# Attention over sixteen maps: the first map's query projection in plain fp32, held loads, and two moved operations

### What does this kernel compute?

```python
# x (128, 128, 1024): maps, channels C, positions N; wq (32, 128); adj (128, 128) serves as wv and wt
x_q = einsum('dc,bcn->bnd', wq, x)
x_k = einsum('dc,bcn->bdn', wq, x)
attn = softmax(einsum('bnd,bdm->bnm', x_q, x_k), axis=-1)
attn = attn / (1e-9 + attn.sum(axis=1, keepdims=True))
x_r = einsum('bdn,bnm->bdm', einsum('dc,bcn->bdn', adj, x) + bv, attn)
t = batchnorm(einsum('dc,bcn->bdn', adj, x - x_r) + bt)     # gamma, beta, mean, var
out = layernorm(x + (x + relu(t)), axis=-1)
```

### What was edited?

The first map's queries come from one plain fp32 product per half of the unrounded x and weights, in place of three fp32r products of the rounded parts; map 0's rounding of x stays, for the values. The products of zeros go from 10 and 6 to 7 and 7. Maps 2 to 4 are loaded only after map 1 has landed. Half of the first score strip is issued ahead of the two constant products. Two operations on 128x1 vectors move from slots 1 and 2 to slots 6 and 7. In stage 1, the first wide pair of map 4 goes from the end of slot 5 to slot 6, behind that slot's scores and ahead of its weighted sum.

```diff
--- before.py
+++ after.py
@@ -232,7 +232,7 @@
 
         START_SLOTS = 2 * NB
 
-        WARM = (10, 6)
+        WARM = (7, 7)
 
         def values_home(b, half):
 
@@ -304,6 +304,8 @@
             sp.wait_ge(x_loaded[0], 16)
             for b in range(1, XSLOTS):
                 sp.dma_start(x_sb[:, b, :], x[b]).then_inc(x_loaded[b], 16)
+                if b == 1:
+                    sp.wait_ge(x_loaded[1], 16)
             for b in range(LAST):
                 if b >= 1 and b - 1 + XSLOTS < B:
                     load_next(b - 1)
@@ -743,12 +745,6 @@
                     split_q(0, 0, 1)
                 if t in (1, 2):
                     first_recip(t - 1)
-                if t == 1:
-                    dve.tensor_tensor(bn_diff[:, :], vec[:, BT:BT + 1], vec[:, MEAN:MEAN + 1],
-                                      ALU.subtract).then_inc(bn_chain, 1)
-                if t == 2:
-                    dve.wait_ge(bn_chain, 3)
-                    dve.tensor_tensor(bn_part[:, :], bn_diff[:, :], bn_scale[:, :], ALU.mult).then_inc(bn_chain, 1)
                 if t == 4:
                     first_recip(2)
                     first_recip(3)
@@ -757,7 +753,12 @@
                 if t == 6:
                     split_q(1, 0)
                     split_q(1, 1)
+                if t == 6:
+                    dve.tensor_tensor(bn_diff[:, :], vec[:, BT:BT + 1], vec[:, MEAN:MEAN + 1],
+                                      ALU.subtract).then_inc(bn_chain, 1)
                 if t == 7:
+                    dve.wait_ge(bn_chain, 3)
+                    dve.tensor_tensor(bn_part[:, :], bn_diff[:, :], bn_scale[:, :], ALU.mult).then_inc(bn_chain, 1)
                     first_recip(5)
                 if t == 8:
                     norm_shift()
@@ -841,14 +842,12 @@
             def project_first(h):
 
                 cols = HALVES[h]
-                o = turn_ps[0:REP, cols]
-                pe.wait_ge(wq_hi_done, 1)
-                pe.wait_ge(x_hi_done, h + 1)
-                pe.matmul(o, wq_hi[:, :], x_hi[:, 0, cols], start=True, stop=False)
-                pe.wait_ge(wq_lo_done, 1)
-                pe.matmul(o, wq_lo[:, :], x_hi[:, 0, cols], start=False, stop=False)
-                pe.wait_ge(first_x_lo_done, h + 1)
-                pe.matmul(o, wq_hi[:, :], x_lo[:, 0, cols], start=False, stop=True).then_inc(q_done, 1)
+                if h == 0:
+                    pe.wait_ge(weights_loaded, 16)
+                    pe.wait_ge(first_half_loaded, 16)
+                else:
+                    pe.wait_ge(x_loaded[0], 16)
+                pe.matmul(turn_ps[0:REP, cols], wq_sb[:, :], x_sb[:, 0, cols], start=True, stop=True).then_inc(q_done, 1)
 
             def keep_warm(products):
 
@@ -856,9 +855,9 @@
                 for _ in range(products):
                     pe.matmul(score_ps[:, 1, 0:P], zeros[:, :], zeros[:, :], start=True, stop=True)
 
-            def scores(b, k):
-                if k == 0 and b < PROJECTED:
-                    pe.wait_ge(q_split, 4 * b + (3 if b == 0 else 4))
+            def scores(b, k, halves=(0, 1)):
+                if k == 0 and 1 <= b < PROJECTED:
+                    pe.wait_ge(q_split, 4 * b + 4)
                 if k == 0 and b >= PROJECTED:
                     pe.wait_ge(q_arranged, b - PROJECTED + 1)
                     pe.wait_ge(queries_loaded[b % 2], 16 * QUERY_READS * ((b - PROJECTED) // 2 + 1))
@@ -868,10 +867,13 @@
 
                     pe.wait_ge(exp_done, NB * b + k - 1)
                 rows = q_side(b, 0)[:, k * P:(k + 1) * P]
-                for cols in HALVES:
-                    done = pe.matmul(score_ps[:, k % 2, cols], rows, q_side(b, 1)[:, cols],
+                for h in halves:
+                    if (b, k) == (0, 0):
+                        pe.wait_ge(q_split, h + 2)
+                    done = pe.matmul(score_ps[:, k % 2, HALVES[h]], rows, q_side(b, 1)[:, HALVES[h]],
                                      start=True, stop=True)
-                done.then_inc(scores_done, 1)
+                if halves[-1] == 1:
+                    done.then_inc(scores_done, 1)
 
             def values_and_adj(b, half):
 
@@ -981,6 +983,7 @@
             pe.wait_ge(adj_scaled_done, 1)
             pe.transpose(att_ps[:, 0, 0:C], adj_scaled[:, :], ident[:, :]).then_inc(const_mm, 1)
             keep_warm(WARM[1])
+            scores(0, 0, (0,))
 
             pe.wait_ge(neg_copied, 1)
             pe.wait_ge(bv_spread, 1)
@@ -988,7 +991,7 @@
             pe.matmul(att_ps[:, 1, C:2 * C], bv_cols[:, :], adj_sT_neg[:, :], start=True,
                       stop=True).then_inc(const_mm, 1)
             for t in range(START_SLOTS):
-                scores(t // NB, t % NB)
+                scores(t // NB, t % NB, (1,) if t == 0 else (0, 1))
                 if t == 1:
                     values_and_adj(0, 0)
                 if t == 2:
@@ -1046,7 +1049,11 @@
                         attend(s, 3)
                         values_and_adj(2, 1)
                         continue
+                    if s == 1 and k == 6:
+                        values_adj_queries(s + 3, 0)
                     attend(s, k)
+                    if s == 1 and k == 5:
+                        continue
                     if s >= 2 and k == 0 and s + 2 < B:
                         values_adj_queries(s + 2, 3)
                     if k >= 5 and s + 3 < B:
```

### What does the profiler show before the change?

How to read it: one execution, slowest core, us unless ns; L and a number is a source line. 1 busy time by engine, 2 the same in 40 slices (tenths; PEclk the granted TensorE clock), 3 DMA queues, 4 the chain that set the end, 5 groups by cost and what they waited for, 6 DMA issues and landing times.

```text
span 366.8 us, 8389 instructions; the slowest of 8 cores (365.4 to 366.8 us)
## 1 busy us (share of the span) xinstructions
PE 353.7 (96%) x2759; PEld 337.9 (92%) x2759; DVE 284.1 (77%) x565; ACT 239.1 (65%) x378; POOL 160.0 (44%) x143
## 2 busy tenths in 40 slices
PE   7899999999999999999999999999999999999990
PEld 6699999999999999999999999999999999999990
DVE  2977976678878887787878888787888878898664
ACT  5687677766667586766758586676858666575410
POOL 1525515643555534355553434555443445331541
PEclk9999999999999999999999999999999999999996
DMA  3600014064463726546461555547264553622112
GB/s 83 218 4 2 1 56 145 31 193 122 176 145 144 167 94 189 152 151 144 171 172 68 183 158 170 119 168 177 80 191 134 181 108 127 162 117 58 60 59 115
DMA packets 28412, 45.78 MB, mean 125 GB/s; under 512 B 3152, under 2 KB 20560, under 8 KB 28368
## 3 DMA queue, kind: packets, MB, share of 16 engines
q1 hardware_dynamic: 28224, 44.97, 40.9%
q10 hardware_dynamic: 144, 0.26, 0.2%
HBM read 26.08 MB, written 19.14 MB: 123 GB/s over the span
## 4 chain that ended last, share of the span: by engine, by line
PE 87%; DMA 3%; DVE 2%; issue 2%; POOL 2%; ACT 1%; DVEq 0%; POOLq 0%; SPq 0%; ACTq 0%
PE att_ps L917 58%; PE score_ps L872 15%; PE turn_ps L906 4%; PE turn_ps L908 4%; PE turn_ps L907 4%; DMA x_sb<-x 3%; POOL x_lo L352 1%; DVE neg_max L622 1%; POOL vt L359 1%; DVE queries L601 0%; DVE last_stats L721 0%; ACT probs L491 0%; PE turn_ps L891 0%; PE turn_ps L892 0%; PE turn_ps L890 0%
## 5 line engine op out<-in xcount | busy, mean ns | idle before, releaser
L917 PEld LDWEIGHTS att_ps<-values,probs 128*128 128x128 f32 x2048 | 247.7, 191 | 12.2 <-issue 1.9
L917 PE MATMUL att_ps<-values,probs 128*128 128x129 f32 x2048 | 249.4, 274 | 1.1 <-POOL values L366 0.8
L491 ACT ACTIVATE probs<-score_ps,neg_max 128x1024 f32<-128x1024 f32 x128 | 142.6, 1114 | 97.9 <-DVE neg_max L622 97.6
L622 DVE TENSOR_REDUCE neg_max<-score_ps 128x1 f32<-128x1024 f32 x128 | 155.8, 1218 | 29.3 <-PE score_ps L872 27.8
L872 PE MATMUL score_ps<-queries 96*128 96x512 f32 x256 | 86.1, 419 | 0.9 <-ACT probs L491 0.9
L382 POOL TENSOR_TENSOR y_sb<-y_sb,x_sb 128x1024 f32<-128x1024 f32 x15 | 35.6, 2375 | 83.5 <-ACT y_sb L501 82.9
L352 POOL TENSOR_TENSOR x_lo<-x_sb,x_hi 128x1024 fp32r<-128x1024 f32 x15 | 35.4, 2363 | 64.8 <-ACT x_hi L450 64.6
L359 POOL TENSOR_TENSOR vt<-vt,value_bias 128x512 f32<-128x512 f32 x32 | 40.8, 1275 | 11.4 <-ACT vt L461 11.4
L674 DVE SCALAR_TENSOR_TENSOR pre<-att_ps,col_inv,vt 128x128 f32<-128x128 f32 x128 | 37.6, 345 | 6.1 <-DVE col_inv L665 2.6
L872 PEld LDWEIGHTS score_ps<-queries 96*128 96x128 f32 x256 | 40.0, 190 | 1.8 <-issue 1.3
L375 POOL TENSOR_TENSOR values<-vt,values 128x256 f32<-128x256 f32 (+1 forms) x45 | 33.6, 760 | 6.2 <-DVE values L655 6.2
(11 more groups left out here) (89 smaller groups left out, 208.4 us busy)
## 6 DMA issues: line engine op xcount, KB each, us to landing
x_sb<-x SPq DMA_DIRECT2D x15, 512.0 KB, 4.0
out<-y_sb SPq DMA_DIRECT2D x15, 512.0 KB, 2.7
shuffle<-squares SPq DMA_DIRECT2D x14, 512.0 KB, 4.4
shuffled<-shuffle SPq DMA_DIRECT2D x56, 128.0 KB, 3.1
q_stage<-q_shuffle SPq DMA_DIRECT2D x39, 128.0 KB, 4.2
queries<-q_shuffle SPq DMA_DIRECT2D x39, 128.0 KB, 4.0
q_shuffle<-q_parts SPq DMA_DIRECT2D x13, 256.0 KB, 2.1
x_sb<-x SPq DMA_DIRECT2D x2, 256.0 KB, 3.8
```

The lines of the kernel that those rows point to most:

```text
L491: act.activation(to, score, ACT.Exp, bias=neg_max[:, p, k:k + 1], accum_out=row_sum[:, p, k:k + 1]).then_inc(exp_done, 1)
L622: dve.tensor_reduce(neg_max[:, b % 2, k:k + 1], score_ps[:, k % 2, :], AX.X, ALU.max, negate=True).then_inc(max_done, 1)
L917: done = pe.matmul(att_ps[:, (b * NO + g) % 2, at:at + VW], probs[:, b % 2, i, j * P:(j + 1) * P], values[:, b % 2, i, :], start=(i == 0 a ...
```

### What were the times without the change?

| | |
|---|---|
| median of 3 runs | 368.15 us (lowest 367.85) |
| profiled execution | 368.31 us, span of its slowest core 366.8 us |
| TensorE busy | 353.7 us (96%) |
| VectorE / ScalarE / GpSimd busy | 284.1 / 239.1 / 160.0 us |
| granted TensorE clock | 0.991 to 0.994 on the eight cores |
| ScalarE starts on: x half 0, weights, x half 1 | 4.41, 5.67, 6.35 us |
| GpSimd starts on map 1's x | 12.34 us |

### What was predicted before the run?

TensorE, busy for 96% of the span, was taken to bound the kernel. From 368.15 us, minus 0.4 (start), minus 0.45 (wide pair), plus 0.5 (vector) gave 367.8 us, range 366.7 to 369.0.

### What happened to the run time?

The kernel needs nearly the same time, 0.38% more.

| | before | after |
|---|---|---|
| median | 368.0 us (4 runs) | 369.45 us (369.12 to 369.66, 4 runs) |
| ratio | | 1.0038, 95% interval 1.0025 to 1.0052 |
| profiled execution | 368.31 us | 369.52 us |
| span of the slowest core | 366.8 us (core 6) | 368.0 us (core 0) |
| TensorE busy, slowest core | 353.7 us | 354.9 us |

The loss is small and clear of the measurement's uncertainty. The forecast was 367.8 us, within 366.7 to 369.0. Three runs told here, at 421.88 us and 424.29 us (kernel before) and 403.66 us (the last experiment), fell in a slower state of the chip and are left out of every ratio.

A forecast was written before the change was run, and what follows sets the result against it.

The forecast's parts named there:

- The vector: VectorE's moved product, held inside GpSimd's 2.39 us subtraction, delays the maximum and what follows by 1.2 us; 0.5 us given back.
- the slack: On TensorE, behind the delayed maximum, exponential and copies: slack hides over half of the 1.2 us delay.
- The start: Up to the first weighted sum: bias add waits only for ScalarE's copy, itself 0.4 us later; sum at 17.4, 0.4 us gained.
- The low rate after a pause: At the fp32 projection, after about 1 us pause: halves cost 1.7 us each, constants about 0.8 us later, time 368.7 us.
- map 1's landing: At the start, with later loads held: map 1 lands about 2 us earlier, ending the bias add's wait for it.
- The wide pair: At map 4's first wide pair: a strip of scores ahead of it fills its 0.47 us wait; 0.45 us gained.

The follow-up runs named there:

- the last experiment: The changed kernel with the two vector operations back in slots 1 and 2 and ten and six products of zeros as before: 367.96 us, ratio 0.9996.

### Why was the prediction wrong?

**The main cause.** The kernel became slower because a product of two 128x1 vectors on VectorE was moved into a stretch where GpSimd subtracts for 2.4 us. It was held until GpSimd ended and took 1.26 us instead of 0.13. The row maximum behind it, its exponential and a copy of ScalarE came as much later, and TensorE reached the second half of map 1's value products 1.11 us later than before. With the vector operations put back alone the kernel took 368.31 us against 369.45; with that move alone made in the kernel before it took 369.26 against 368.21. Each time it is 1.1 us.

The rest of the change is worth almost nothing in the metric: with the vector operations back, 368.31 us is 0.1 us from the kernel before, inside the uncertainty. On the median core of an execution the same kernel is 0.3 us shorter than the kernel before (365.6 against 365.9), and the slowest core is 0.2 us longer (366.8 against 366.6). So the wide pair's gain is there, and a slow start on the latest core takes it away again.

**The vector: mechanism right, size wrong.** The prediction said that the product would be held as the subtraction had been, that the maximum would come 1.2 us later, and that TensorE's slack would hide over half, leaving 0.5 us. The delay was 1.2 us, and the step that failed is the slack: little of the delay was hidden. By the starts on TensorE, between the first value product and the next scores the stretch grew by 0.19 us (1.74 to 1.93), from there to the scores after them by 0.57 (1.80 to 2.37), and from those to the second value product by 0.35 (0.56 to 0.91): 1.11 us. The first part is the vector subtraction, which now stands ahead of another maximum; with only the product moved one slot later, 0.18 us of the 1.11 were left (4.27 us against 4.09 with both put back). The other two, 0.92 us, are the held product: first TensorE waits for the exponential, then for ScalarE's copy, which sits behind that exponential in ScalarE's order, so what the first wait had not taken of the delay was met at the second. The term was 1.1 us, not 0.5.

**The start: the step that failed in sign.** The prediction had the first weighted sum 0.4 us earlier: the held loads would free GpSimd's bias add from its wait for map 1, and ScalarE's copy ahead of it would come only 0.4 us later. On the slowest core the sum came 0.45 us later. The bias add waited for map 1 before, and then only for ScalarE's copy. But the copy came 1.11 us later (15.15 instead of 14.04). Most of the missing part is the rate of TensorE. The seven products of zeros ended at 4.74 us, TensorE stood still for 0.78 us until the weights landed, and the four fp32 instructions of the projection took 3.70 us. 1.88 us is what they take at best, so they ran at half the rate, which is the lower of the clock's two levels (1.2 GHz) against the upper (2.4 GHz). In three profiled kernels with seven products of zeros, eight cores paused for 0.78 to 1.06 us. On the five that then took 3.70 us the constant products start at 11.09 to 12.03 us, on the three that took 1.93 us at 10.13 to 10.34: the lower rate costs 0.75 us or more. With ten products of zeros, and so no pause, the four instructions took 1.88 to 2.7 us on all sixteen cores profiled. The low rate after a pause was the prediction's stated way to be not faster, with 0.8 us for it and 1.7 us for each half (1.85 measured); its 368.7 us does not follow from 367.8 + 0.8, which is 368.6. It was left out of the sum, and happened on two of eight cores. The kernel's time is that of its slowest core, and those two have the longest spans (368.0 and 367.8 us, the others 366.0 to 367.0).

The Trainium skill's page "TensorE: Matmul & The Clock Gate", section "What's actually happening", says that a gate lets through half of the clock's pulses until the engine has been busy. The traces agree: 3.70 us against 1.88 for the same four instructions.

**The prediction also took map 1's landing from the slowest core alone.** In the kernel before, GpSimd starts on map 1 at 12.34 us there, but at 8.89 to 11.39 on the other seven, and five of these had a wait of only 0.16 or 0.17 us ahead of the sum. In the kernel with the vector move alone, where no load is held, GpSimd starts on map 1 at 8.73 to 10.99 us and the sum waits 0.16 or 0.17 us on all eight cores. So the wait of 0.82 us belonged to one core of one execution, and what the held loads gained was not measured by itself. In the changed kernel GpSimd had ended map 1 and stood still for 3.08 us before the bias add on the slowest core, so an earlier landing was time that nobody used.

**The wide pair: right.** 0.45 us was forecast. The stretch from the pair to the last transpose is 0.41 us shorter on the slowest core (294.80 to 294.39), since a strip of scores that had to be computed anyway now fills a wait of 0.47 us. With the vector move alone in the kernel before, the wait was still 0.47 us and the stretch 294.80 to 294.91 us on the eight cores; so the pair's gain is its own.

**The sum.** The forecast was -0.4 - 0.45 + 0.5 from 368.15 us. Measured between the slowest cores it is +0.45 at the first weighted sum, +1.11 for the vector, +0.07 up to the pair and -0.41 behind it: +1.22 us of span, and 1.45 us in the medians. The +0.07 belongs to the vector move as well: that stretch is 31.78 to 31.82 us with the move alone, and 31.70 to 31.77 without.

**What stays open.** With the vector back and the products of zeros as before the kernel took 367.96 us against 368.01. The median core gained 0.3 us of the wide pair's 0.4, the slowest core almost nothing (366.3 against 366.5). Whether the fp32 product, the half strip ahead of the constant products, which waits up to 0.50 us for VectorE, or the spread of the loads holds the slowest core back is not shown.

### What carries over to other kernels?

Before a small VectorE operation with two SBUF inputs is moved to "where it does not matter", look at what GpSimd runs at that moment: a 128x1 operation can cost the rest of a 2.4 us one, and it holds the whole queue behind it. When an operation in a chain slips, price it at each later point where the chains meet, in the order of each engine, and not by the slack of the first. For a kernel timed by its slowest of eight cores, read the cores with the latest loads too: a pause that only they have can set the time. And read a wait on all cores, and in a second execution where there is one, before it is counted as a gain: here one core of eight had the 0.82 us.

### What was unexpected in the hardware?

A VectorE tensor_tensor with two SBUF inputs that started inside GpSimd's subtraction ended with it, to 0.02 us, on all eight cores of the changed kernel and of the one with the vector move alone. The kernel before shows it without any experiment. On core 2, where map 1 had landed early, GpSimd ran its subtraction from 10.07 to 12.45 us, and the vector subtraction at 14.48 took 0.14 us:

```profile
14.48 0.14 DVE L747 TENSOR_TENSOR bn_diff<-weights_sb 128x1 f32<-128x1 f32 x1
...
10.07 2.38 POOL L352 TENSOR_TENSOR x_lo<-x_sb,x_hi 128x1024 fp32r<-128x1024 f32 x1
```

On the slowest core of the same execution, where GpSimd's one ended at 15.90 us, it took 0.98 us and ended at 15.92; on two others, where GpSimd ended at 14.94 and 14.77 us, it took 0.65 and 0.47 and ended at 14.96 and 14.78. Being at the same time as a GpSimd operation is not enough to be held. With the product moved one slot later, it and GpSimd's next operation started within 0.02 us of each other: on one core the product was held (0.41 us), on seven it was not (0.15). Operations with one SBUF input were not held: a reciprocal inside GpSimd's subtraction took 0.15 us (at 29.04, in the kernel with the product one slot later), a maximum from PSUM its usual 1.2. The Trainium skill's page "SBUF — State Buffer", section "Who interferes with whom", states that a VectorE instruction with two SBUF inputs contends with a GpSimd instruction that reads SBUF, and its section "SBUF: two separate sides" that the one that starts later is fully blocked. These runs agree: 1.26 us against 0.13, ending within 0.02 us of GpSimd.

The profile's clock column does not show the lower level of the clock at the start. In the slices of the changed kernel's slowest core (from and to in us, its length, the busy time of the five engines, the granted clock, DMA share and GB/s) it stands at 1.00 while the projection runs at half rate, so the level is inferred from the durations:

```profile
7.00:8.00 1.00, 1.00 (x2) 0.28 (x1) 0.48 (x2) 0.40 (x1) 0.82 (x1) 1.00 0.92 193
8.00:9.00 1.00, 1.00 (x2) 0.18 (x1) 0.56 (x3) 0.67 (x2) 0.40 (x1) 1.00 0.82 332
```

The loss is not certain either: of the eight cores that paused in the three profiled kernels with seven products of zeros, five took 3.70 us and three 1.93, and their pauses do not tell them apart (0.78 to 1.06 us and 0.83 to 1.03).
